# A sandwich layer on 8 cores: first stage with wv ahead of x, and passage to FFN1 without GpSimd arithmetic

## The chip, the cores and the metric

The kernel runs on the 8 NeuronCores of one Trainium2 chip. Each core computes one of the 8 batch rows by itself; nothing is exchanged. The metric is the device time in microseconds of the slowest core.

## The reference, cut to what matters

```python
x = x + layernorm(attn(layernorm(x)))        # x: (8, 2048, 2048) f32
x = x + layernorm(ffn(layernorm(x)))

# attn: q = x Wq^T (16 heads of 128), k, v = x Wk^T, x Wv^T (4 heads), rotary on q and k,
#       f(a) = elu(a) + 1, causal linear attention with the running state sum f(k) v^T
#       and the running sum of f(k) as denominator, then @ Wo^T
# ffn:  ternary weights q(w) = clip(round(w / (mean|w| + eps)), -1, 1), hidden size 5632
#       (sigmoid(x q(w1)^T) * (x q(w2)^T)) q(w3)^T
```

## The kernel before, in words

Tokens go in 16 tiles of 128. The stages follow one another on each core.

- First stage (`v_unit`). GpSimd (POOL) issues the loads of the 16 x tiles of 1 MB into 4 buffers; tile i is loaded when tile i-4 is normalized (`a_xn`). VectorE (DVE) takes statistics (`stat1`) and rescales (`norm1`), ScalarE (ACT) gives the reciprocal deviation (`rstd1`), TensorE (PE) transposes (`t1`), ACT evicts (`evict1`), PE multiplies by wv (`v_unit`, 16 matmuls), ACT copies (`copy_v`). Weights come over the "ring": 4 slots of 0.5 MB (128x1024 f32), loaded by SyncE (SP) in the order of the class `Pieces`. A slot is free again when ACT (casts of wv, wk, wq, wo, or a "gamma" piece) or DVE (a gamma piece) has used its piece. Gamma pieces are slices of w1 and w2 of which only the sum of absolute values is taken, for the threshold of the ternary weights. There are 176 of them, spread over the stages.
- Units: 80 units r of 16 matmuls (key and query projections), with rotary and elu on DVE and ACT, and the attention steps woven in from unit 22 on. Two or three ring pieces belong to each unit.
- Output projection: per tile i four products of 16 matmuls (b = 0 to 3), `copy_o`, the first normalization (`stat_o`, `aggr_o`, `rstd_o`, `neg_mean`, `x_bias`, `x1_tile`), the second (`rstd_x1`, `norm2`), transposes `t2`, and `evict2` to `xt`. At tile 11 the threshold is made. From tile 12 on the first strip of w1 and w2 becomes ternary in four pieces (`signs0` on ACT, `tern0` on DVE).
- FFN1: 88 units of 7 products of 8 matmuls (P1 to P7, a Winograd form of 2x2 blocks), 44 hidden blocks by 2 token spans. Strips of w1 and w2 are made ternary (`sign_a`, `sign_b` on ACT, `tern` on DVE) and combined (`sums`). The token side needs T1, T2, T3 (in place in `xt`) and N4: for the first span of 512 tokens they are made in `diffs`; N4 of the first span, and all four of 384 of the 512 columns of the second, by five subtractions on POOL. ACT takes snapshots of the products (`snap_s1`, `snap_z5`, `snap_u`), DVE combines them (`c12`, `c11`, `c22`), ACT applies the gates, DVE writes the hidden block (`hid1`, `hid2`). Units 0 and 1 are of the first span, 2 and 3 of the second.
- FFN2: 16 units v of 7 products of 22 matmuls, two tiles and half of the columns each. DVE makes `stage_sums` of the hidden tile for unit v+1 between the combinations of unit v. From v = 8 on the rows are finished (`finish`: statistics, deviation, `bias_d`, two additions, store).

Each engine works through its own list in the order written; the order between engines is by semaphores. So a wait in a list holds everything behind it. The lists of ACT and DVE in the passage to FFN1 are written out by hand: ACT has `sign_a(2), evict2(14), snap_s1(0), rstd_o(15), sign_b(2), x_bias(15), snap_z5(0), sign_a(3), snap_u(0), ...`, DVE has `sums(0)`, the statistics of tile 15, `tern(2), norm2(15), tern(3), sums(1), c12(0), c11(0), c22(0), ...`.

## Time and profile before

| | us |
|---|---|
| runs shown (3) | 2485.86, 2509.22, 2754.99; median 2509.22 |
| profiled execution | 2484.45 |
| its span on the slowest core (core 0) | 2482.9 |
| spans of all cores | 2471.0 to 2482.9 |
| busy in the span: PE | 2311.7 (93%) |
| DVE | 1608.5 (65%) |
| ACT | 1239.2 (50%) |
| POOL | 156.1 (6%) |
| moved by DMA | 526.54 MB, mean 212 GB/s |

The span is the time from the first to the last instruction of the slowest core in one profiled execution. Busy shares are means over stages with different limits; the rows below are by stage.

### The profile page before, as it was taken

What the parts mean: (1) busy time and instruction counts of PE and PEld (TensorE: products, weight loads), DVE (VectorE), ACT (ScalarE), POOL (GpSimd) and SP (SyncE); (2) the same over time, 40 slices, a digit from 0 to 9 for tenths busy, and PEclk for the clock granted to TensorE, in tenths of its full rate; (3) what the DMA queues carried; (4) which work ended last, traced back from release to release, by engine and by line L of the source; (5) the groups of instructions that cost most, each with busy time, mean ns of one, the idle gap of its engine ahead of it and who ended that gap; (6) DMA issues with size and microseconds to landing.
All of it is one profiled execution on the core that took longest, in us unless ns stands there. A gap on an engine that the chain in (4) does not pass through costs nothing.

```text
span 2482.9 us, 34104 instructions; the slowest of 8 cores (2471.0 to 2482.9 us)
## 1 busy us (share of the span) xinstructions
PE 2311.7 (93%) x11044; PEld 1047.6 (42%) x11044; DVE 1608.5 (65%) x2058; ACT 1239.2 (50%) x1599; POOL 156.1 (6%) x169
## 2 busy tenths in 40 slices
PE   4798999989997599999999999999999999999997
PEld 2443444434443244444444444444444444444443
DVE  5567888857675867777757888888875333325553
ACT  4755777875645355554656666666673000011222
POOL 0000000000000500000001011111110000000000
PEclk9899999999999799999999999999999999999998
DMA  8888888758743157776635666767665633257763
GB/s 276 260 244 246 260 266 269 243 195 267 242 155 134 51 193 242 246 235 245 229 136 197 219 233 217 238 216 235 221 233 179 212 128 115 95 213 256 258 244 142
DMA packets 95260, 526.54 MB, mean 212 GB/s; under 512 B 10544, under 2 KB 10672, under 8 KB 58992
## 3 DMA queue, kind: packets, MB, share of 16 engines
q1 hardware_dynamic: 71728, 405.60, 50.6%
q0 software_dynamic: 23360, 118.76, 13.8%
q8 instruction: 94, 1.54, 0.2%
q14 instruction: 78, 0.64, 0.1%
HBM read 439.12 MB, written 85.20 MB: 211 GB/s over the span
## 4 chain that ended last, share of the span: by engine, by line
PE 65%; DMA 10%; DVE 9%; issue 9%; ACT 7%; DVEq 0%; ACTq 0%; SPq 0%; POOLq 0%
PE psa L757 22%; PE psa L846 14%; PE psb L757 9%; PE psb L846 6%; DMA arena<-w1s 5%; PE psa L698 4%; PE psa L613 4%; PE psb L698 2%; DMA arena<-w2s 2%; PE psa L598 1%; DMA arena<-wv 1%; ACT arena L1039 1%; DMA arena<-wqk 1%; DVE arena L1194 1%; DVE arena L1334 1%
## 5 line engine op out<-in xcount | busy, mean ns | idle before, releaser
L757 PE MATMUL psa<-arena 128*128 128x512 f16 x3520 | 792.7, 380 | 39.7 <-ACT arena L1057 12.1
L757 PEld LDWEIGHTS psa<-arena 128*128 128x128 f16 x3520 | 341.7, 98 | 468.8 <-issue 71.0
L846 PE MATMUL psa<-arena 128*128 128x512 fp8e4 x1760 | 387.6, 381 | 5.6 <-DVE arena L1595 4.9
L757 PE MATMUL psb<-arena 128*128 128x512 f16 x1408 | 327.9, 381 | 16.8 <-DVE arena L1344 16.8
L613 PE MATMUL psa<-arena 128*128 128x512 bf16 x1280 | 311.5, 379 | 3.8 <-DVE arena L1236 3.8
L846 PEld LDWEIGHTS psa<-arena 128*128 128x128 f16 x1760 | 172.6, 98 | 215.5 <-issue 10.0
L757 PEld LDWEIGHTS psb<-arena 128*128 128x128 f16 x1408 | 138.3, 98 | 184.7 <-issue 20.6
L613 PEld LDWEIGHTS psa<-arena 128*128 128x128 bf16 x1280 | 121.0, 98 | 143.4 <-issue 14.0
L1039 ACT ACTIVATE arena<-arena 128x2048 f16<-128x2048 f32 x86 | 171.7, 1997 | 12.5 <-DVE arena L1334 12.5
L1031 ACT ACTIVATE arena<-arena 128x2048 f16<-128x2048 f32 x86 | 171.8, 1998 | 8.0 <-DMA arena<-w1s 8.0
L1529 DVE TENSOR_TENSOR arena<-arena 128x2816 f16<-128x2816 f16 (+1 forms) x64 | 97.4, 1529 | 116.5 <-DMA arena<-hids 98.8
L1070 ACT ACTIVATE arena<-arena 128x512 f32<-128x512 f32 x88 | 55.0, 625 | 214.0 <-DVE arena L1392 213.5
L698 PE MATMUL psa<-arena 128*128 128x512 bf16 x688 | 158.3, 384 | 1.3 <-DVE arena L1236 1.3
L846 PE MATMUL psb<-arena 128*128 128x512 fp8e4 x704 | 157.2, 379 | 0.0
L1334 DVE TENSOR_TENSOR arena<-arena 128x2048 f16<-128x2048 f16 x86 | 122.7, 1427 | 46.8 <-ACT arena L1039 45.9
L1419 DVE TENSOR_TENSOR arena<-psa,arena 128x512 f16<-128x512 f32 x88 | 60.8, 691 | 134.6 <-PE psa L757 134.0
L1048 ACT ACTIVATE arena<-arena 128x2048 bf16<-128x2048 f32 x44 | 88.3, 2006 | 89.9 <-DVE arena L1438 89.9
L1194 DVE BATCH_NORM_STATS2 arena<-arena 128x6 f32<-128x512 f32 x192 | 120.5, 677 | 18.4 <-DMA arena<-x 15.5
L899 ACT ACTIVATE arena<-arena 128x1024 f32<-128x1024 f32 x98 | 103.0, 1052 | 51.5 <-DMA arena<-w1s 36.8
L1190 DVE TENSOR_REDUCE arena<-arena 128x1 f32<-128x1024 f32 x78 | 94.6, 1213 | 37.2 <-DMA arena<-w1s 30.8
L846 PEld LDWEIGHTS psb<-arena 128*128 128x128 f16 x704 | 68.9, 98 | 83.1
L1438 DVE SCALAR_TENSOR_TENSOR arena<-arena 128x2048 fp8e4<-128x2048 f32 x44 | 103.2, 2346 | 0.0
(139 smaller groups left out, 2568.2 us busy)
## 6 DMA issues: line engine op xcount, KB each, us to landing
arena<-w3s SPq DMA_DIRECT2D x88, 1024.0 KB, 6.0
arena<-w1s SPq DMA_DIRECT2D x90, 512.0 KB, 6.0
arena<-w2s SPq DMA_DIRECT2D x90, 512.0 KB, 5.8
arena<-w1s SPq DMA_DIRECT2D x43, 1024.0 KB, 7.5
arena<-w2s SPq DMA_DIRECT2D x43, 1024.0 KB, 6.2
arena<-hids SPq DMA_DIRECT2D x13, 2816.0 KB, 12.2
arena<-x POOLq DMA_DIRECT2D x32, 1024.0 KB, 8.4
hids<-arena POOLq DMA_DIRECT2D x44, 512.0 KB, 7.6
```

What stands on the lines that cost most here:

```text
L613: mm = pe.matmul(bank(r % 3), w[:, 128 * d:128 * d + 128], xn_all[:, tb, d], start=(d == 0), stop=(d == 15))
L698: return pe.matmul(bank(BR[u % 6]), q_all[:, oc, 128 * i:128 * i + 128], wo_t[:, oc, 512 * b:512 * b + 512], start=(oc == 0), stop=(oc == 15))
L757: mm = pe.matmul(bank(dst), w[:, 128 * d:128 * d + 128], x(d), start=(first and d == 0), stop=(d == 7), skip_group_check=True)
L846: mm = pe.matmul(bank(dst), w, cb[sl][:, k], start=(first and k == 0), stop=(k == KP - 1), skip_group_check=True)
L899: act.activation(src, src, AF.Abs, accum_out=gcol[:, k:k + 1]).then_inc(r_act, 1)
L1031: act.activation(aw(hc, 2 * w, 2), land[SC.slot[n]], AF.Sign, bias=thr[:, 2 * w:2 * w + 1])
L1039: act.activation(sgn2, land[SC.slot[n]], AF.Sign, bias=thr[:, 2 * w + 1:2 * w + 2]).then_inc(c_sgn, 1)
L1190: dve.reduce_sum(gcol[:, k:k + 1], ring[n % 4], axis=AXL.X, apply_absolute_value=True).then_inc(r_dve, 1)
L1194: return dve.bn_stats(st_[:, 6 * b:6 * b + 6], src[:, 512 * b:512 * b + 512]).then_inc(s, 1)
L1334: dve.tensor_tensor(dst, dst, sgn2, OP.add).then_inc(c_q, 1)
L1438: dve.scalar_tensor_tensor(dst, land[SC.slot[n]], thr[:, 4:5], sgz, OP.is_gt, OP.subtract, saturate=False).then_inc(c_w3, 1)
L1529: ins = dve.tensor_tensor(own(n, k0, k1), a, b, op)
```

## The change

- First stage: the wk pieces belong to tiles 7 to 14 (before 4 to 11), and no gamma piece is in the stage; one more gamma piece goes to DVE in each odd unit from 68 on, the rest to the projection. The loads of x tiles 1, 2 and 3 wait for the casts of wv pieces 1, 3 and 5. SP waits for normalized tiles before the wk pieces, and loads the tables last. The first V product takes wv piece by piece. The lists of ACT, DVE and PE for the first two tiles are in that order.
- Projection: `t2(i - 2)` stands behind the first product of tile i (before `t2(i - 1)` behind the last). ACT has `x_bias` and `copy_o(i, 0)` ahead of `evict2`. The four pieces of the first strip are made at tiles 12 and 13, two each. The sum for the threshold is at tile 11.
- Passage: POOL has no arithmetic; the subtractions are on DVE (`n4_first`, `t1_second` to `n4_second`, in parts of 384 and 128 columns). Units 1 and 2 of FFN1 have the order P1, P2, P4 of the unit before, P5, P6, P3, P7. The waits of the first units are for single tiles and banks. `t2(14)` is inside unit 0. The lists of ACT and DVE are in a new order.
- FFN2: in unit 0 all four `stage_sums` of unit 1 come behind the combinations with P3 and P7.
- End: in unit 15 the last block is read from PSUM by the statistics and the addition, without a copy; bias, additions and stores go by halves of 1024 columns (`finish_last`).

The diff, cut (context, new names of semaphores and the split of `sums` into its four parts are left out):

```diff
...
-        for i in range(1, NT):
-            if 4 <= i < 12:
-                put(("x", i), "A", "wk", i - 4)
-            if i >= 6:
-                gamma(("x", i), "A")
+        for i in range(7, 15):
+            put(("x", i), "A", "wk", i - 7)
...
+                if r % 2:
+                    gamma(("u", r), "D")
...
             for i in range(1, NT):
-                if i == 8:
+                if i >= 7:
+                    sp.wait_ge(a_xn, min(i, 15) - 3)
+                if i == 15:
-                if i == 9:
...
             for r in range(2):
-                sp.wait_ge(y_st[r], 16 * 8)
+                sp.wait_ge(y_st[r], 16 * 9)
+                if 1 <= i <= 3:
+                    pool.wait_ge(r_act, PC.cast[("wv", 2 * i - 1)])
...
-            pool.wait_ge(b_u, 64)
-            pool.wait_ge(x_t, 12)
-            pool.tensor_tensor(n4q[0], xt[:, 8:16, 0:512], t2q[0], OP.subtract).then_inc(x_n, 1)
-            pool.wait_ge(b_xnt, 30)
-            lo, hi, w = slice(512, 896), slice(1536, 1920), slice(0, 384)
-            pool.tensor_tensor(t1q[1][:, :, w], xt[:, 0:8, hi], xt[:, 0:8, lo], OP.subtract).then_inc(x_g, 1)
-            pool.wait_ge(x_g, 1)
-            pool.tensor_tensor(t2q[1][:, :, w], xt[:, 8:16, hi], t1q[1][:, :, w], OP.subtract).then_inc(x_g, 1)
-            pool.tensor_tensor(xt[:, 0:8, hi], xt[:, 8:16, hi], xt[:, 0:8, hi], OP.subtract).then_inc(x_g, 1)
-            pool.wait_ge(x_g, 3)
-            pool.wait_ge(c_sgn, 2)
-            pool.tensor_tensor(n4q[1][:, :, w], xt[:, 8:16, lo], t2q[1][:, :, w], OP.subtract).then_inc(x_g, 1)
...
-                    pool.wait_ge(d_y, 4 * (v - 8) + 2 * r + 2)
-                    pool.dma_start(out=y[128 * t:128 * t + 128, :], in_=x1d[r]).then_inc(y_st[r], 16)
+                    if v < 15:
+                        pool.wait_ge(d_y, 4 * (v - 8) + 2 * r + 2)
+                        pool.dma_start(out=y[128 * t:128 * t + 128, :], in_=x1d[r]).then_inc(y_st[r], 16)
+                        continue
+                    for b in range(2):
+                        pool.wait_ge(d_y, 4 * (v - 8) + 4 * r + 2 * b + 2)
+                        pool.dma_start(out=y[128 * t:128 * t + 128, 1024 * b:1024 * b + 1024],
+                                       in_=x1d[r][:, 1024 * b:1024 * b + 1024]).then_inc(y_st[r], 16)
...
-                if i == 0:
-                    pe.wait_ge(r_act, PC.cast[("wv", 7)])
                 for d in range(16):
+                    if i == 0 and d % 2 == 0:
+                        pe.wait_ge(r_act, PC.cast[("wv", d // 2)])
-            t1(0)
-            for i in range(NT):
+            for i in range(2):
+                t1(i)
+                v_unit(i)
+            t1(2)
+            for i in range(2, NT):
...
-                if i == 1:
-                    pe.wait_ge(t_x, 64)
-                    pe.wait_ge(t_st, 60)
+                    if b == 0 and i >= 2:
+                        if i == 2:
+                            pe.wait_ge(t_x, 64)
+                            pe.wait_ge(t_st, 60)
+                        if i == 12:
+                            pe.wait_ge(g_thr, 1)
+                        t2(i - 2, (5, 6))
-                    pe.wait_ge(g_thr, 1)
-                t2(i - 1, (5, 6))
...
-                    pe.wait_ge(b_xnt, 30)
-                    pe.wait_ge(b_cp, 64)
+                    pe.wait_ge(b_xnt, 28)
+                    pe.wait_ge(b_cp, 61)
+                if u == 1:
+                    pe.wait_ge(b_cp, 62)
+                if u == 2:
+                    pe.wait_ge(b_xnt, 32)
...
                 if u == 2:
-                    pe.wait_ge(x_t, 16)
-                    pe.wait_ge(x_g, 4)
+                    pe.wait_ge(y_t1, 2)
...
+                if u == 2:
+                    pe.wait_ge(y_n4, 2)
+                if u == 2:
+                    pe.wait_ge(y_t2, 2)
...
+                if u == 2:
+                    pe.wait_ge(y_t3, 2)
-                p5(u)
-                if u >= 1:
+                if u in (1, 2):
+                    p2(u)
+                    p5(u)
+                else:
+                    p5(u)
+                    if u >= 1:
+                        p4(u - 1)
+                if u == 0:
+                    pe.wait_ge(b_cp, 64)
+                    t2(14, (2, 7))
...
-                p2(u)
+                if u not in (1, 2):
+                    p2(u)
...
+            act.activation(lnv2, eps_ln, AF.Ln)
+            use_pieces(("x", 0), 0, 2)
-            use_pieces(("x", 0))
-            for i in range(NT):
+            use_pieces(("x", 0), 2, 4)
+            evict1(0)
+            use_pieces(("x", 0), 4, 8)
+            rstd1(1)
+            evict1(1)
+            copy_v(0)
+            rstd1(2)
+            for i in range(2, NT):
-                if i >= 1:
-                    copy_v(i - 1)
-                if i >= 1:
-                    use_pieces(("x", i))
+                copy_v(i - 1)
+                use_pieces(("x", i))
...
-                             hv(bankh(((5, 6) if i < 15 else (2, 7))[half]))).then_inc(b_xnt, 1)
+                             hv(bankh(((5, 6) if i < 14 else (2, 7))[half]))).then_inc(b_xnt, 1)
...
+                x_bias(i - 1)
+                copy_o(i, 0)
-                x_bias(i - 1)
-                copy_o(i, 0)
-                if i >= 12:
-                    signs0(i - 12)
-            sign_a(2)
-            evict2(14)
+                if i in (12, 13):
+                    signs0(2 * (i - 12))
+                    signs0(2 * (i - 12) + 1)
+            rstd_o(15)
-            rstd_o(15)
-            sign_b(2)
+            snap_u(0)
+            sign_a(2)
+            sign_b(2)
+            rstd_x1(15)
-            snap_u(0)
-            rstd_x1(15)
+            evict2(14)
+            snap_s1(1)
+            snap_z5(1)
-            snap_s1(1)
-            snap_z5(1)
+            snap_u(1)
-            snap_u(1)
...
-                act.activation(x1d[r], x1d[r], AF.Identity, bias=nmr2[r]).then_inc(d_xb, 1)
+                for xh in ([x1d[r]] if n < 14 else [x1d[r][:, 0:1024], x1d[r][:, 1024:2048]]):
+                    act.activation(xh, xh, AF.Identity, bias=nmr2[r]).then_inc(d_xb, 1)
...
-                act.wait_ge(gp["P4"], v + 1)
-                act.copy(o2[v % 2][:, 1, 0], bank(PX[m % 3])).then_inc(d_cp, 1)
+                if v < 15:
+                    act.wait_ge(gp["P4"], v + 1)
+                    act.copy(o2[v % 2][:, 1, 0], bank(PX[m % 3])).then_inc(d_cp, 1)
...
-            stat1(0)
-            for i in range(NT):
+            for i in range(2):
+                stat1(i)
+                norm1(i)
+            stat1(2)
+            for i in range(2, NT):
-                use_pieces(("x", i))
...
-            def diffs(j):
-                q = 0 if j < 12 else 1
+            def diffs0(j):
-                w = slice(128 * (j % 4), 128 * (j % 4) + 128)
-                n = 3 * (j - 8) if j < 12 else 12
+                w = slice(128 * (j - 8), 128 * (j - 8) + 128)
+                n = 3 * (j - 8)
-                dve.tensor_tensor(t1q[q][:, :, w], xt[:, 0:8, hi], xt[:, 0:8, lo], OP.subtract).then_inc(x_t, 1)
+                dve.tensor_tensor(t1q[0][:, :, w], xt[:, 0:8, hi], xt[:, 0:8, lo], OP.subtract).then_inc(x_t, 1)
-                dve.tensor_tensor(t2q[q][:, :, w], xt[:, 8:16, hi], t1q[q][:, :, w], OP.subtract).then_inc(x_t, 1)
+                dve.tensor_tensor(t2q[0][:, :, w], xt[:, 8:16, hi], t1q[0][:, :, w], OP.subtract).then_inc(x_t, 1)
-                if j >= 12:
-                    dve.wait_ge(x_t, n + 3)
-                    dve.tensor_tensor(n4q[q][:, :, w], xt[:, 8:16, lo], t2q[q][:, :, w],
-                                      OP.subtract).then_inc(x_t, 1)
+            def n4_first():
+                dve.wait_ge(b_u, 64)
+                dve.wait_ge(x_t, 12)
+                dve.tensor_tensor(n4q[0], xt[:, 8:16, 0:512], t2q[0], OP.subtract).then_inc(x_n, 1)
+            def span1(g):
+                a, b = ((12, 15), (15, 16))[g]
+                return (slice(128 * (a - 8), 128 * (b - 8)), slice(128 * a, 128 * b),
+                        slice(128 * (a - 12), 128 * (b - 12)))
+            def t1_second(g):
+                lo, hi, w = span1(g)
+                dve.wait_ge(b_xnt, 30 + 2 * g)
+                dve.tensor_tensor(t1q[1][:, :, w], xt[:, 0:8, hi], xt[:, 0:8, lo], OP.subtract).then_inc(y_t1, 1)
+            def t2_second(g):
+                lo, hi, w = span1(g)
+                dve.wait_ge(y_t1, g + 1)
+                dve.tensor_tensor(t2q[1][:, :, w], xt[:, 8:16, hi], t1q[1][:, :, w], OP.subtract).then_inc(y_t2, 1)
+            def t3_second(g):
+                lo, hi, w = span1(g)
+                dve.wait_ge(y_t1, g + 1)
+                dve.tensor_tensor(xt[:, 0:8, hi], xt[:, 8:16, hi], xt[:, 0:8, hi], OP.subtract).then_inc(y_t3, 1)
+            def n4_second(g):
+                lo, hi, w = span1(g)
+                if g == 0:
+                    dve.wait_ge(c_sgn, 2)
+                dve.wait_ge(y_t2, g + 1)
+                dve.tensor_tensor(n4q[1][:, :, w], xt[:, 8:16, lo], t2q[1][:, :, w], OP.subtract).then_inc(y_n4, 1)
...
+                if i == 11:
+                    dve.wait_ge(r_act, NRA)
+                    dve.wait_ge(r_dve, NRD)
+                    dve.reduce_sum(gsum[:, 0:1], gcol[:, 0:88], axis=AXL.X)
+                    dve.reduce_sum(gsum[:, 1:2], gcol[:, 88:176], axis=AXL.X).then_inc(g_sum, 1)
...
-                if i == 10:
-                    dve.wait_ge(r_act, NRA)
-                    dve.wait_ge(r_dve, NRD)
-                    dve.reduce_sum(gsum[:, 0:1], gcol[:, 0:88], axis=AXL.X)
-                    dve.reduce_sum(gsum[:, 1:2], gcol[:, 88:176], axis=AXL.X).then_inc(g_sum, 1)
...
                 if 10 <= i <= 13:
-                    diffs(i - 2)
-                if i >= 12:
-                    tern0(i - 12)
-            sums(0)
+                    diffs0(i - 2)
+                if i in (12, 13):
+                    tern0(2 * (i - 12))
+                    tern0(2 * (i - 12) + 1)
+            sums(0, (0,))
+            sums(0, (1,))
+            sums(0, (2, 3))
...
-            norm2(15)
+            c22(0)
+            n4_first()
+            norm2(15)
-            c22(0)
+            t1_second(0)
-            diffs(15)
+            t1_second(1)
+            t2_second(0)
+            t2_second(1)
+            t3_second(0)
+            t3_second(1)
+            n4_second(0)
+            n4_second(1)
...
+            def finish_last(c21):
+                v, p = 15, FUN[15][1]
+                blocks = [[o2[1][:, 0, 0], o2[1][:, 0, 1]], [c21, o2[1][:, 1, 1]]]
+                def aggr(r):
+                    t = 2 * p + r
+                    dve.wait_ge(d_bn, 4 * v + 3 + r)
+                    dve.bn_aggr(mv[r], st2[:, 24 * t:24 * t + 24]).then_inc(d_st, 1)
+                def shift(r):
+                    dve.wait_ge(d_r, 15 + r)
+                    dve.tensor_scalar(nmr2[r], mv[r][:, 0:1], rstd[r], -1.0, OP.mult, OP.mult).then_inc(d_nm, 1)
+                def add(r, b):
+                    xv = x1d[r].rearrange("p (b h o) -> p b h o", b=2, o=512)
+                    dve.wait_ge(d_xb, 15 + 2 * r + b)
+                    dve.scalar_tensor_tensor(xv[:, b, 1], blocks[r][b], rstd[r], xv[:, b, 1],
+                                             OP.mult, OP.add).then_inc(d_y, 1)
+                    dve.scalar_tensor_tensor(xv[:, b, 0], o2p[:, r, b], rstd[r], xv[:, b, 0],
+                                             OP.mult, OP.add).then_inc(d_y, 1)
+                aggr(0)
+                shift(0)
+                dve.wait_ge(gp["P4"], v + 1)
+                at = 24 * (2 * p + 1) + 12
+                dve.bn_stats(st2[:, at:at + 6], c21).then_inc(d_bn, 1)
+                aggr(1)
+                dve.wait_ge(sp_ld, 16 * 8)
+                add(0, 0)
+                shift(1)
+                add(0, 1)
+                add(1, 0)
+                add(1, 1)
-                stage_sums(v + 1, 0)
-                stage_sums(v + 1, 1)
+                if v:
+                    stage_sums(v + 1, 0)
+                    stage_sums(v + 1, 1)
-                stage_sums(v + 1, 2)
+                if v:
+                    stage_sums(v + 1, 2)
-                stage_sums(v + 1, 3)
+                for n in ([3] if v else range(4)):
+                    stage_sums(v + 1, n)
+                if v == 15:
+                    finish_last(bank(PX[m % 3]))
+                    continue
```

## Rows read from the trace of the kernel before

**Rows 1.** Stages: length; busy us (instructions) of PE, PEld, DVE, ACT, POOL; clock; DMA share; GB/s
```profile
0.00:126.50 126.50, 76.39 (x513) 42.24 (x514) 65.52 (x102) 71.85 (x116) 8.80 (x20) 0.95 0.86 264
126.50:569.00 442.50, 409.44 (x1977) 180.95 (x1976) 339.48 (x603) 308.72 (x504) 2.10 (x4) 1.00 0.84 249
569.00:788.70 219.70, 211.53 (x1131) 100.83 (x1128) 151.04 (x217) 119.83 (x197) 14.27 (x27) 0.99 0.63 200
788.70:873.10 84.40, 43.36 (x193) 18.53 (x193) 57.23 (x40) 30.16 (x34) 34.82 (x6) 0.76 0.16 62
...
1925.30:1970.90 45.60, 40.70 (x179) 17.82 (x178) 16.89 (x20) 2.34 (x4) 1.61 (x2) 0.93 0.67 216
...
2465.40:2482.90 17.50, 0.33 (x2) 0.00 (x0) 6.05 (x7) 4.73 (x5) 1.06 (x2) 0.60 0.29 120
```
**Rows 2.** The same view, the middle of the first stage
```profile
60.00:100.00 40.00, 27.91 (x188) 15.16 (x186) 23.54 (x36) 25.44 (x43) 3.17 (x6) 0.83 0.98 283
```
**Rows 3.** Timeline, first stage: start, us, engine, line, operation, operands, [idle before, releaser]
```profile
34.25 1.04 ACT L917 CAST arena<-arena 128x1024 bf16<-128x1024 f32 x1 [0.21 <-DMA arena<-wv]
...
87.95 1.06 ACT L899 ACTIVATE arena<-arena 128x1024 f32<-128x1024 f32 x1 [6.06 <-DMA arena<-w1s]
...
114.17 1.06 PE L578 MATMUL psb<-arena 128*128 128x128 bf16 x16
...
118.52 1.06 PE L578 MATMUL psb<-arena 128*128 128x128 bf16 x16
```
**Rows 4.** Waits of PE, 788 to 900 us: us in total, times, longest
```profile
PE psb L757 <- DVE arena L1344: 16.8, 1, 16.8
PE psa L757 <- DVE arena L1334: 11.0, 1, 11.0
PE psa L757 <- ACT arena L1008: 10.2, 1, 10.2
```
**Rows 5.** Timeline, passage to FFN1, POOL and DVE
```profile
812.36 7.92 POOL L538 TENSOR_TENSOR arena<-arena 128x4096 f16<-128x4096 f16 x1
...
840.27 6.71 POOL L547 TENSOR_TENSOR arena<-arena 128x3072 f16<-128x3072 f16 x1 [0.20 <-POOL arena L544]
...
814.11 13.20 DVE L1334 TENSOR_TENSOR arena<-arena 128x2048 f16<-128x2048 f16 x1
...
886.98 1.22 DVE L1334 TENSOR_TENSOR arena<-arena 128x2048 f16<-128x2048 f16 x1
```
**Rows 6.** DMA issues, 0 to 130 us: count, size, median us to landing
```profile
arena<-cosd SPq DMA_DIRECT2D x1, 512.0 KB, 12.2
arena<-sind SPq DMA_DIRECT2D x1, 512.0 KB, 21.0
```
**Rows 7.** Waits of ACT, 126 to 260 us
```profile
ACT arena L899 <- DMA arena<-w1s: 25.6, 14, 4.5
```
**Rows 8.** Waits of PE, 572 to 790 us; then two timeline rows of one tile
```profile
PE psb L578 <- DVE arena L1308: 6.5, 6, 2.3
PE psb L578 <- DVE arena L1374: 2.0, 1, 2.0
...
745.64 1.91 ACT L1008 COPY arena<-psb 128x1024 f16<-128x1024 f16 x2
...
749.55 2.35 DVE L1294 SCALAR_TENSOR_TENSOR arena<-arena 128x2048 f32<-128x2048 f32 x1 [3.50 <-ACT arena L997]
```
**Rows 9.** Chain that ended last, FFN1: start, us, what
```profile
859.50 10.36 PE psa L757 x48
```
**Rows 10.** Costliest groups: busy us, mean ns, idle before
```profile
L1031 ACT ACTIVATE arena<-arena 128x2048 f16<-128x2048 f32 x86 | 171.8, 1998 | 8.0 <-DMA arena<-w1s 8.0
```
**Rows 11.** Timeline, FFN2's first unit
```profile
1952.67 3.36 DVE L1529 TENSOR_TENSOR arena<-arena 128x2816 f16<-128x2816 f16 x2 [20.80 <-DMA arena<-hids]
...
1959.02 12.01 PE L846 MATMUL psa<-arena 128*128 128x512 fp8e4 x44 [4.90 <-DVE arena L1595]
```
**Rows 12.** Timeline, end of the kernel
```profile
2475.59 1.28 DVE L1580 SCALAR_TENSOR_TENSOR arena<-arena 128x1024 f32<-128x1024 f32 x1
2477.43 0.53 POOL L568 DMA_DIRECT2D y<-arena  x1 [6.53 <-DVE arena L1580]
```

43 lines of the change are left out of this document (24 added, 19 removed).

## The prediction

> **What bounds the kernel now.** I read the table of stages first, then the waits of the engine that has the stage, then single rows. The table [rows 1] says where TensorE (PE) is not the clock of the kernel. It is busy 76.4 of the first 126.5 us, 409.4 of the 442.5 us that follow (queries, keys and attention, below "the units"), 211.5 of 219.7 us in the output projection, and only 43.4 of 84.4 us between the last projection product and the end of FFN1's third unit. At the start of FFN2 it has 40.7 of 45.6 us, and the last 17.5 us hold almost no PE work. FFN1 from 873 us on and FFN2 from 1971 us on are PE's own, and no edit touches their loops. So the change can earn in the first 126.5 us, in the 84.4 us, and a little in four other places.
>
> First stage: from 60 to 100 us the transfers are busy 98% at 283 GB/s and PE has only 27.9 of 40 us [rows 2]. This is a stage of bytes. ScalarE stands behind a ring piece for 6.1 us at 87.95, in front of the normalizing step that feeds PE [rows 3]. Its last tiles are PE's own: one every 4.35 us (114.17 to 118.52) [rows 3], until the end at 126.4.
>
> Passage to FFN1: PE waits 16.8, 11.0 and 10.2 us for single instructions [rows 4]. The first two are VectorE (DVE) instructions that a GpSimd (POOL) instruction overlaps: the 128x2048 f16 addition of line 1334 takes 13.20 us at 814.11 and 1.22 us at 886.98, where POOL is idle [rows 5]. POOL's five subtractions cover 812.4 to 847.0 us.
>
> **Part 1, first stage.** It now moves x 16.8 MB, wv 4.2, wk 4.2, tables and constants 1.2, together 26.4 MB. Ten gamma pieces (5.2 MB) leave it: six go to the units from 68 on, four to the projection. Two bounds for its end:
> - Bytes: 26.4 MB / 283 GB/s = 93 us, plus 3 us until the first transfer runs, is 96 us for the last x tile, which shares the queues with the tables. From its landing to the end of its V product I take 10 us (statistics, rescaling, transposes, eviction, product). That gives 106 us.
> - PE: the last wv cast came at 34.25 us with four x tiles beside it [rows 3]. Now x1 to x3 wait for casts 1, 3 and 5, so about 7.8 MB are in front of it: 3 + 27.6 = 31 us. The first product, paced piece by piece by wv, ends about 31.5. The next two tiles are serial, about 6 us each as an estimate, then 14 times 4.35 us: 104 us.
>
> I take the later, 106 us: 20 us gained. PE at 104 alone would make it 22; a rate 10% lower would make it 11.
> The waits added here: POOL's queue holds x2, x3 and x4 behind the wait for a wv cast, which costs nothing, since DVE could not finish tile 1 before ScalarE comes to it behind wv anyway. SP's queue now holds wk, then the tables and all later pieces behind the wait for normalized tiles. The tables used to take 12 and 21 us to land [rows 6]; issued at about 88 us they land at 100 to 109, and the first unit wants them at about 110. Cover is thin: without it, up to 3 us.
> A rule of the Trainium skill stands against my byte bound. The page "DMA: Bandwidth & Descriptors", section "Where 436 GB/s comes from", gives about 358 GB/s for each core as what HBM allows. By that figure the bytes would be through at 77 us and PE's 104 would hold, 2 us better. The rows show 283 GB/s at 98% busy, and I go by them.
>
> **Part 2, what the units make of it.** They are nearly bound by transfers too: in the first third ScalarE waits 25.6 us for gamma pieces [rows 7]. Before, the ring was full when they began and the transfers had had slack ahead of them (a share of 0.86 over the first stage, against 0.98 in its middle [rows 1, 2]). Now they begin straight behind a saturated queue, one or two pieces short, at about 2 us each. I take a loss of 2 us, with bounds 0 (a full ring) and 10 (four pieces short, and the tables late). The six extra pieces from unit 68 on cost DVE 1.2 us in every second unit, in a place where it has about a quarter of its time free (339.5 of 442.5 us busy [rows 1]): nothing; were it full, 7 us. First stage and units together: 18 us gained, 8 to 28.
>
> **Part 3, output projection.** PE waits 6.5 us in six places for the second normalization and 2.0 us for the thresholds [rows 8]. Both go: the transposes of tile i-2 now stand behind the first quarter of tile i, 3.45 us later than those of tile i-1 did, and the bias addition precedes the 1.91 us eviction, which lies inside the 3.50 us that DVE waits per tile [rows 8]. The paired signs of tiles 12 and 13 take DVE, as an estimate, 3 to 5 us beyond its old place; the new slack of 3.45 + 1.9 us covers most of that. I take 8 us gained (4 to 9). What is late next is the last tile's statistics, counted below as up to 2 us.
>
> **Part 4, passage to FFN1.** PE's work from the last projection product to the end of the third unit: 20 products of 8 matmuls, 1.73 us each by the 10.36 us of 48 [rows 9], and two transposes of 0.9 us (4.35 less 3.45): 36.4 us. It took 84.4, so 48 are lost: 38.0 in the three waits, the rest in smaller waits and in stretches at 1.2 GHz behind them (the granted clock of the stage is 0.76).
> After the change, from the end of the projection as 0:
> - Ternary piece 0 is ready, so product P1 starts at once. P5 needs the first sum (0.7 us behind the end). P6, P3, P2 and P7 follow snapshots of 0.6 us; the bias addition of tile 15 (2.0 us) sits in front of the second snapshot and costs PE about 1.5 us. First unit done at about 12.
> - The second unit's P1 wants the addition of strip 2: two signs of 2 us [rows 10] behind the snapshots at 7, then 1.2 us on DVE: 12 to 13. Its P5 wants strip 3: signs until 15.5, addition, first sum: 17.5, which P1, P2 and the first unit's P4 cover. P7 stands behind a table load and two gates: about 1 us.
> - The third unit wants tile 15 transposed and evicted (26 us, about when PE comes to it), then T1, T2, T3 and N4 of the second span. These eight subtractions, for which DVE's 1.22 us per 2048 gives 1.8 us for 3072 columns and 0.7 for 1024, are 10 us, and N4 of the first span 2.4 us. They are interleaved so that P5, P6, P7 and P4 each find theirs done 0.5 to 3 us ahead.
>
> That sums to 39.5 us with 3 us of small waits: 45 us gained. If DVE's queue slips by its whole slack it is 35; if nothing waits, 48. The cover of the DVE work is PE's own order (P2 and P4 ahead of P5).
>
> **Part 5, FFN2's first unit.** PE waits 4.90 us for a combination that is queued behind a sum, which waits 20.8 us for the hidden tile from memory; the next 44 matmuls take 12.01 us where 44 x 0.216 is 9.5 [rows 11]. Moving the sums behind the combinations takes both: 7 us. Next late is the hidden tile itself: it lands at about 1952.6, PE wants it for P1 of the next unit at 1958.7, and the first sum at 1963. Bounds 4.9 and 7.4.
>
> **Part 6, end.** The last two additions end at 2476.87 and the last store is issued at 2477.43, 5.5 us before the end of the span [rows 12]. PE ends at 2465.4. Now the statistics read PSUM directly (done at 2466.4), the second tile's variance is through at 2467.8 behind the first tile's halved bias, and DVE does eight half-size additions of 0.7 us in four pairs, bound by the bias halves: last pair done at about 2472.3. The last 0.5 MB leaves behind three others at 1.3 us intervals, 1.8 us of traffic each; I take 4.6 us to land. End at 2477: 6 us gained (4 to 7).
>
> **Sum.** 18 + 8 + 45 + 7 + 6 = 84 us. The profiled execution took 2484.45 us for a span of 2482.9. 2484.5 - 84 = 2400.5. It is the lowest of the runs shown (2485.86 lowest, median 2509.22), and I predict against it.
>
> **The rivals.**
> - The byte queue only moves (0.12). If the units are bound by the ring throughout, what the first stage gains is given back as pieces arrive late: 5 instead of 18, so 2414 us. For it: DMA share 0.84 over the units with 33 us of PE idle [rows 1]. Against: 5.2 MB really move to where the share is lower.
> - DVE becomes the passage's bound (0.14). It takes five long instructions from POOL, and each DVE instruction ahead of a combination holds PE. If the second span's subtractions come one PE product late each and the signs' chain slips, 10 to 12 us: 2412.
> - The transfers give more (0.08): ring full at the units, first stage at PE's bound, 28 to 30 instead of 18: 2389.
> - The passage doesn't get what it is meant to (0.03). If DVE's 13.20 us came from its operands and not from POOL beside it, only the 10.2 us and some of the clock return: 35 less, 2436. Against: 1.22 us for the same form a little later.
> - Slower (0.01). One place: the 4-slot ring of the units. 193 pieces in 442.5 us are 2.29 us a piece, 9.2 us a slot. Should the late tables and x tiles leave a queue from which landing never recovers, each of 199 pieces costs more. It turns slower by over 2% (past 2534) once the units lose 136 us, 0.68 us a piece, a slot cycle of 11.9 us: 2540. Nothing but the first stage shows such landing times, with x tiles in the queue that the units don't have.
> - Otherwise my forecast (0.62).
>
> **How the numbers follow.** Forecast 2400. The range takes in the bounds of parts 1, 2 and 4 and the first four rivals: 2380 to 2438. 2% of 2484.5 is 50 us, about what a measurement of this kernel can tell from none, so faster means under 2434.8: all but part of the fourth rival, the slower one and unnamed mishaps. Faster 0.94, same 0.05, slower 0.01.
>
> **What would show it.** V products end at 103 to 112 us with transfers over 95% busy; first wait for a piece in the units earlier than before. No PE wait of over 2 us in the projection. DVE's line 1334 instructions at 1.2 us throughout, POOL without arithmetic, no PE wait of over 3 us behind the projection, and 38 to 44 us where 84.4 stood. No 4.9 us wait in FFN2's first unit. Span end 11 to 13 us behind PE's last matmul. The forecast is wrong if the units' PE idle time grows by more than 10 us, or if PE waits for the second span's subtractions.

## The result, and the profile after

| | before | after |
|---|---|---|
| median of 5 runs, us | 2509.22 | 2408.74 |
| lowest and highest, us | 2485.86, 2754.99 | 2399.72, 2690.9 |
| profiled execution, us (slowest core's span) | 2484.45 (2482.9) | 2408.74 (2407.2) |
| granted clock, least and most of the cores | 0.980, 0.984 | 0.993, 0.995 |

The ratio of after to before is 0.9649, with a 95% interval of 0.9608 to 0.969. It, like every mean over executions below, is made from executions in which neither half of the chip had its clock reduced; both medians of the table are taken over all executions, so they are not to be divided. The forecast was 2400, range 2380 to 2438.

The slowest core's stages after the change, to be read against [rows 1]. The columns are length; busy us (instructions) of PE, PEld, DVE, ACT, POOL; granted clock; DMA share; GB/s. In order: first stage, units, projection, the passage to the end of FFN1's third unit and one product more, the same passage without that product, FFN2's first unit, and the last 11.6 us.

```profile
0.00:109.10 109.10, 77.42 (x512) 41.19 (x513) 65.27 (x102) 61.84 (x97) 8.79 (x20) 0.94 0.82 262
109.10:514.10 405.00, 374.88 (x1813) 165.31 (x1810) 322.07 (x572) 284.05 (x466) 0.00 (x0) 1.00 0.87 255
514.10:770.10 256.00, 245.96 (x1296) 117.18 (x1296) 175.79 (x256) 151.14 (x244) 16.37 (x31) 0.99 0.69 223
770.10:811.10 41.00, 39.02 (x201) 17.76 (x200) 37.04 (x46) 28.07 (x32) 0.54 (x1) 1.00 0.27 103
770.10:809.50 39.40, 37.42 (x194) 17.08 (x193) 35.55 (x44) 26.84 (x30) 0.54 (x1) 1.00 0.28 107
1862.40:1903.10 40.70, 40.70 (x190) 18.46 (x189) 16.87 (x20) 2.93 (x5) 1.61 (x2) 1.00 0.82 289
2395.60:2407.20 11.60, 0.00 (x0) 0.00 (x0) 6.20 (x11) 3.83 (x6) 2.13 (x4) 0.68 0.45 182
```

The passage is the row to look at. Its length was 84.4 us with PE busy 43.36 in 193 matmuls at a granted clock of 0.76 [rows 1]; the same work now takes 39.4 us with PE busy 37.42 at 1.00. The same matmuls take less busy time at the higher clock, so part of the waits was paid twice, once as a wait and once as slower work behind it. FFN2's first unit shows no idle time of PE at all (40.70 of 40.7, with eleven matmuls more in the row than in [rows 1]), where 4.9 us were idle and the clock was 0.93. The split between units and projection is set elsewhere than in [rows 1] (there 569.00 us, here the start of the first projection product), so those two rows are compared only in the table below.

The whole table, as means over all eight cores of each profiled execution, in us. A stage is counted from the last matmul start of the stage before to its own; "V end" is the start of the last matmul of the first stage. I use this table to compare stages, since single cores differ by up to 20 us in span.

| kernel | V end | units | projection | FFN1 | FFN2 | tail | span |
|---|---|---|---|---|---|---|---|
| before | 125.1 | 392.4 | 262.0 | 1139.0 | 540.1 | 17.6 | 2476.3 |
| after | 107.5 | 396.9 | 254.7 | 1091.1 | 532.7 | 12.7 | 2395.6 |
| e1_first | 107.7 | 398.2 | 263.8 | 1139.4 | 540.3 | 17.3 | 2466.7 |
| e2_passage | 127.3 | 392.7 | 254.5 | 1091.5 | 540.2 | 17.6 | 2423.8 |
| e3_ends | 126.4 | 395.7 | 262.0 | 1138.9 | 532.7 | 12.7 | 2468.4 |
| e4_dve | 125.7 | 391.7 | 262.1 | 1114.9 | 540.2 | 17.6 | 2452.2 |
| e5_idle_pool | 108.7 | 397.0 | 255.0 | 1107.0 | 532.7 | 12.5 | 2412.8 |
| e6_first2 | 106.3 | 398.9 | 255.0 | 1091.4 | 532.7 | 12.6 | 2396.8 |
| e7_pieces | 109.1 | 394.8 | 254.3 | 1091.0 | 532.7 | 12.5 | 2394.3 |
| e8_gammas | 119.7 | 397.4 | 254.4 | 1090.7 | 532.7 | 12.6 | 2407.4 |
| e9_after | 109.0 | 397.8 | 254.6 | 1091.2 | 532.7 | 12.9 | 2398.2 |
| e10_moved | 114.8 | 399.3 | 263.6 | 1139.0 | 540.9 | 17.3 | 2474.8 |
| e11_late | 108.3 | 385.2 | 260.9 | 1090.8 | 532.7 | 12.3 | 2390.2 |
| e12_both | 106.5 | 392.0 | 261.4 | 1091.4 | 532.7 | 12.6 | 2396.5 |

FFN1, FFN2, tail and projection repeat within 1 us between kernels that have the same code there. The first two columns don't: over the four kernels that share both stages with before, the sum of the two lies between 517.4 and 522.1. A difference of 2 us there is not to be told from none.

The row of before is low besides. Its profiled execution has a mean span of 2476.3 us; the 32 executions of before that were run beside e1 to e12 lie between 2477.4 and 2491.1, with a mean of 2483.1. The eight executions of after (five of them e9's) lie between 2394.0 and 2398.2, with a mean of 2396.2. So the change saves 86.9 us in the mean span, about what the ratio says, and the table shows 6 us less of it. The stages that repeat are not touched by this; what is missing belongs to before's first stage and units.

Of the 80.7 us between the two rows, FFN1 has 47.9, the first stage 17.6, FFN2 7.4, the projection 7.3, the tail 4.9, and the units take 4.5 back.

PE is busy 2305.8 us in all, 96% of the span.

Most of FFN1's gain is in the passage: from the last projection matmul to the last one of the third unit the mean over the cores went from 85.6 to 39.0 us, 46.6 less, and the rest of FFN1 from 1053.4 to 1052.1.

More views of after, on core 1. First the timeline of DVE in the passage (start, us, engine, line, operation, operands, idle time before and its releaser). Line 1391 is before's line 1334, the one of 13.20 us in [rows 5].

```profile
781.77 1.16 DVE L1391 TENSOR_TENSOR arena<-arena 128x2048 f16<-128x2048 f16 x1
...
783.45 2.28 DVE L1355 TENSOR_TENSOR arena<-arena 128x4096 f16<-128x4096 f16 x1
786.48 1.22 DVE L1391 TENSOR_TENSOR arena<-arena 128x2048 f16<-128x2048 f16 x1 [0.75 <-ACT arena L1065]
...
799.68 1.75 DVE L1370 TENSOR_TENSOR arena<-arena 128x3072 f16<-128x3072 f16 x1
```

The additions are at 1.2 us, and the subtraction of 4096 columns that POOL did in 7.92 us [rows 5] takes DVE 2.28. PE's waits from 750 to 850 us (us in total, times, longest), against 16.8, 11.0 and 10.2 in [rows 4]. The second of them still lies in the projection, ahead of the transposes at 758.89:

```profile
PE psa L759 <- DVE arena L1402: 2.6, 2, 2.2
PE psb L575 <- DVE arena L1338: 2.1, 1, 2.1
PE psa L759 <- DVE arena L1391: 0.7, 1, 0.7
```

Then the last stretch of the timeline. The last addition ends at 2401.99 and the last store is issued at 2402.54, 4.7 us before the end of the span; PE's last sums are read out of PSUM at 2395.34. It is the chain that was forecast.

```profile
2395.34 0.70 DVE L1679 BATCH_NORM_STATS2 arena<-psa 128x6 f32<-128x512 f32 x1 [0.83 <-PE psa L866]
...
2401.24 0.75 DVE L1672 SCALAR_TENSOR_TENSOR arena<-arena 128x512 f32<-128x512 f32 x1
...
2402.54 0.53 POOL L564 DMA_DIRECT2D y<-arena  x1 [0.79 <-DVE arena L1672]
```

### The profile page after: what moved, and what is told of

Its sections match the earlier page's. It is cut to its first block, busy times and chain, and to the rows that moved or that the text cites. A ratio compares the mean times of both kernels' runs of the same rounds, so it can differ in the third digit from the quotient of the medians.

```text
span 2407.2 us, 34133 instructions; the slowest of 8 cores (2386.2 to 2407.2 us)
## 1 busy us (share of the span) xinstructions
PE 2305.8 (96%) x11044; PEld 1045.4 (43%) x11044; DVE 1595.8 (66%) x2074; ACT 1233.9 (51%) x1587; POOL 122.9 (5%) x166
## 4 chain that ended last, share of the span: by engine, by line
PE 67%; DMA 10%; DVE 8%; issue 8%; ACT 6%; DVEq 0%; ACTq 0%; SPq 0%; POOLq 0%
PE psa L759 23%; PE psa L866 15%; PE psb L759 9%; PE psb L866 6%; PE psa L698 5%; DMA arena<-w1s 4%; PE psa L613 3%; PE psb L698 3%; DMA arena<-w2s 2%; DMA arena<-x 2%; DMA arena<-wqk 2%; DVE arena L1222 1%; ACT arena L1065 1%; ACT arena L919 1%; ACT arena L937 1%
## 5 line engine op out<-in xcount | busy, mean ns | idle before, releaser
L866 PE MATMUL psa<-arena 128*128 128x512 fp8e4 x1760 | 385.2, 379 | 0.7 <-ACT arena L1190 0.7
L613 PEld LDWEIGHTS psa<-arena 128*128 128x128 bf16 x1280 | 121.5, 98 | 144.0 <-issue 15.3
L1391 DVE TENSOR_TENSOR arena<-arena 128x2048 f16<-128x2048 f16 x86 | 104.8, 1219 | 47.6 <-ACT arena L1065 47.2
L1218 DVE TENSOR_REDUCE arena<-arena 128x1 f32<-128x1024 f32 x85 | 103.0, 1212 | 42.4 <-DMA arena<-w1s 32.5
L919 ACT ACTIVATE arena<-arena 128x1024 f32<-128x1024 f32 x91 | 95.6, 1052 | 45.4 <-DMA arena<-w1s 33.5
```

What stands on the lines that cost most here:

```text
L613: mm = pe.matmul(bank(r % 3), w[:, 128 * d:128 * d + 128], xn_all[:, tb, d], start=(d == 0), stop=(d == 15))
L866: mm = pe.matmul(bank(dst), w, cb[sl][:, k], start=(first and k == 0), stop=(k == KP - 1), skip_group_check=True)
L919: act.activation(src, src, AF.Abs, accum_out=gcol[:, k:k + 1]).then_inc(r_act, 1)
L1218: dve.reduce_sum(gcol[:, k:k + 1], ring[n % 4], axis=AXL.X, apply_absolute_value=True).then_inc(r_dve, 1)
L1391: dve.tensor_tensor(dst, dst, sgn2, OP.add).then_inc(c_q, 1)
```

## The experiments

The first three split the change by place. The next two ask what made the passage long. The rest are about the first stage and the units, where the forecast missed.

**e1_first: the first stage alone.** Before, with the new loads, pieces and orders of the first stage, and the sum of the gammas at tile 11 as the later pieces demand.

```diff
+        for i in range(7, 15):
+            put(("x", i), "A", "wk", i - 7)
...
+                if r % 2:
+                    gamma(("u", r), "D")
```

> The kernel before with the first stage's part alone (order of wv, x, wk and tables, gamma pieces moved, threshold sum at tile 11). If the parts are independent: the last V matmul starts at about 107.5 us on the mean of the cores (before 125), the units lose 3 to 5 us of it, the whole is 12 to 14 us shorter than before. If the first stage's gain were only lent, because the same pieces wait on the same ring later, the whole is within 5 us of before. If the gain hangs on the passage's new lists (DVE free earlier), it is under 8 us.

2477.2 us, ratio 0.9938 (0.9921 to 0.9955). V end 107.7 as in after, 17.4 less; units +5.8 on before's row. Without the new projection the later pieces also cost 1.8 us there. The row is 9.6 us below before's, but e1's four executions have a mean span of 2466.5 where the thirteen of before beside them have 2482.7: 16.2 us less. That the units give a third back is therefore a reading of two single executions, and the executions as a whole don't show it.

**e2_passage: projection and passage alone.** All of parts 3 and 4, nothing else.

```diff
-            pool.tensor_tensor(n4q[0], xt[:, 8:16, 0:512], t2q[0], OP.subtract).then_inc(x_n, 1)
...
+            n4_first()
+            norm2(15)
...
+                        t2(i - 2, (5, 6))
```

> The kernel before with the projection's and the passage's part alone (no POOL arithmetic, new lists, transposes of tile i-2). Theory of independent parts: projection 7 us and passage 48 us shorter, the whole 53 to 56 us below before. Rival: part of the 48 us belongs to the changed first stage or end (other DMA timing); then the whole gains under 45 us.

2433.54 us, ratio 0.9782 (0.9753 to 0.981): 47.5 us less in FFN1 and 7.5 in the projection. Neither needs the first stage. The mean span is 52.5 us less between the two rows, and 57.2 over the executions (2425.5 in four, against the same 2482.7).

**e3_ends: FFN2's first unit and the end alone.**

```diff
-                stage_sums(v + 1, 0)
-                stage_sums(v + 1, 1)
+                if v:
+                    stage_sums(v + 1, 0)
+                    stage_sums(v + 1, 1)
...
+                    finish_last(bank(PX[m % 3]))
```

> The kernel before with FFN2's first unit and the last tile's end alone. Theory: 7.4 us from the 4.9 us wait and the slow matmuls behind it, 4.9 us at the end, together 12.3 us. Rival: the hidden tile for the second unit comes late instead and takes back the 7.4 us; then 5 us in all.

2484.62 us, ratio 0.9956 (0.9942 to 0.997). The stages show 7.4 and 4.9 us, 12.3 together; the rows' mean spans show 7.9, because this execution's first two stages came out 4.6 us longer than before's, with the same code in them. Over six executions the mean span is 2470.2, 12.5 less than before's 2482.7, as the stages say. The rival, a late hidden tile that takes the 7.4 back, did not come.

**e4_dve: only the engine of five subtractions.** Before, in all its old orders, but with POOL's five subtractions put into DVE's queue.

```diff
-            pool.tensor_tensor(n4q[0], xt[:, 8:16, 0:512], t2q[0], OP.subtract).then_inc(x_n, 1)
...
+            dve.tensor_tensor(n4q[0], xt[:, 8:16, 0:512], t2q[0], OP.subtract).then_inc(x_n, 1)
```

> The kernel before with POOL's five subtractions moved to DVE, every other order as it was (one behind the second normalization of tile 15, four behind the first unit's hidden block). Theory that POOL beside DVE makes DVE's 13.2, 7.0, 7.0 and 6.3 us: the same instructions take 1.2, 1.3, 1.2 and 0.7 us, DVE gains 30 us and pays 9 us for the work, PE's waits of 16.8 and 11.0 us shrink to under 5 us together, the passage is 20 to 30 us shorter, and the rest of the 48 us is the order of the lists. Rival, that the operands or the moment make DVE slow: the long instructions stay and the whole is the same or slower by up to 9 us.

2472.64 us, ratio 0.991 (0.9889 to 0.993), and FFN1 24.1 us less (over four executions the mean span is 25.9 less): half of the passage's gain, from handing work to an engine that was already the one PE waited for. The timeline of its DVE (core 2; line 1322 is the 13.20 us line of before):

```profile
819.64 1.16 DVE L1322 TENSOR_TENSOR arena<-arena 128x2048 f16<-128x2048 f16 x1
...
824.17 1.22 DVE L1322 TENSOR_TENSOR arena<-arena 128x2048 f16<-128x2048 f16 x1
```

And its PE waits around the passage: the 16.8 and 11.0 us of [rows 4] are gone, the 10.2 us for ACT stands to the tenth. That one belongs to the order of the lists, which this kernel left alone.

```profile
PE psa L745 <- ACT arena L996: 10.2, 1, 10.2
...
PE psb L745 <- DVE arena L1332: 2.6, 1, 2.6
PE psa L745 <- ACT arena L1050: 2.2, 1, 2.2
PE psa L745 <- DVE arena L1312: 2.1, 1, 2.1
```

**e5_idle_pool: after, with POOL busy for nothing.** Five subtractions of 128x2048 f16 on POOL behind the last normalized tile; their results go to free memory and are used by nobody (ACT waits for them only where it next writes that memory).

```diff
+            for n in range(5):
+                if n:
+                    pool.wait_ge(x_g, n)
+                pool.tensor_tensor(idle_t, xt[:, 8:12, 0:512], xt[:, 12:16, 0:512], OP.subtract).then_inc(x_g, 1)
```

> The changed kernel with five subtractions of 2048 f16 columns on POOL whose result nobody uses, from tile 15's first normalization on, into memory that is free there. No engine waits for them until FFN1's hidden block 19. Theory that POOL's arithmetic beside DVE is what costs: DVE's instructions with two inputs in memory beside them take 4 to 8 us where they took 0.7 to 2.3, and the passage (41 us) grows by 15 to 30 us. Rival, that the passage was gained by the order of the lists alone: nothing changes, 0 to 2 us.

2422.24 us, ratio 0.9712 (0.9684 to 0.9739), FFN1 15.9 us more than after's. POOL's five first, one by one, then DVE, on core 2:

```profile
777.24 4.09 POOL L544 TENSOR_TENSOR arena<-arena 128x2048 f16<-128x2048 f16 x1
781.47 4.88 POOL L544 TENSOR_TENSOR arena<-arena 128x2048 f16<-128x2048 f16 x1
786.48 5.91 POOL L544 TENSOR_TENSOR arena<-arena 128x2048 f16<-128x2048 f16 x1
792.54 4.84 POOL L544 TENSOR_TENSOR arena<-arena 128x2048 f16<-128x2048 f16 x1
797.52 4.31 POOL L544 TENSOR_TENSOR arena<-arena 128x2048 f16<-128x2048 f16 x1
```
```profile
776.23 2.47 DVE L1229 BATCH_NORM_STATS2 arena<-arena 128x6 f32<-128x512 f32 x4
...
778.99 3.42 DVE L1398 TENSOR_TENSOR arena<-arena 128x2048 f16<-128x2048 f16 x1
782.34 0.68 DVE L1473 TENSOR_TENSOR arena<-psa,arena 128x512 f32<-128x512 f32 x1
782.94 5.55 DVE L1362 TENSOR_TENSOR arena<-arena 128x4096 f16<-128x4096 f16 x1
788.41 5.06 DVE L1398 TENSOR_TENSOR arena<-arena 128x2048 f16<-128x2048 f16 x1
793.58 4.35 DVE L1409 TENSOR_TENSOR arena<-arena 128x1024 f16<-128x1024 f16 x1
797.85 4.54 DVE L1411 TENSOR_TENSOR arena<-arena 128x1024 f16<-128x1024 f16 x1
802.31 0.68 DVE L1414 TENSOR_TENSOR arena<-arena 128x1024 f16<-128x1024 f16 x1
```

POOL's five end at 781.33, 786.35, 792.39, 797.38 and 801.83. The five of DVE's f16 instructions that start inside them end at 782.41, 788.49, 793.47, 797.93 and 802.39, which is 1.1, 2.1, 1.1, 0.55 and 0.56 us behind those ends: about what the same instructions take alone (1.22, 2.28, 1.22, 0.68 and 0.68). So an instruction of 0.68 us takes 4.4 or 4.5, and one of 1.2 takes 3.4 or 5.1. It is not a slowdown by a factor; it is waiting for the other engine's instruction to end, and then the usual time. POOL waits in its turn: less the time for which a DVE instruction still runs inside them, its second to fifth take 3.9 us each, the first 4.09. The statistics at 776.23 and the addition with a PSUM operand at 782.34 keep their 2.47 and 0.68 us. The Trainium skill, page "SBUF — State Buffer", section "🔬 SBUF: two separate sides", describes an exclusive lock on the port pair that the two engines share, held for a whole instruction, which a DVE instruction in a 2-port mode or with two SBUF inputs wants against a GpSimd instruction that reads SBUF; these end times agree, the addition with one input from PSUM too.

The kernel before had the same in its own order, on core 0:

```profile
820.24 5.98 POOL L541 TENSOR_TENSOR arena<-arena 128x3072 f16<-128x3072 f16 x1
826.36 6.79 POOL L543 TENSOR_TENSOR arena<-arena 128x3072 f16<-128x3072 f16 x1
...
827.23 7.00 DVE L1308 TENSOR_SCALAR arena<-arena 128x2048 f16<-128x2048 f32 x1
```

The addition of 13.20 us [rows 5] starts inside POOL's subtraction of 7.92 us and ends at 827.31, 1.09 us behind the end of the next one (826.22): it lost the turn once and waited for two. Why it lost it no run shows. The instruction behind it is tile 15's second normalization, with a single input in SBUF; it waited too, 7.00 us where after has 1.34 for it.

**e6_first2: transposes and normalization of x1 earlier.** After, with tile 1's transposes inside tile 0's product, and its normalization ahead of wv's last pieces on ACT and DVE.

```diff
+                    if i == 0 and d == 12:
+                        t1(1)
...
-            use_pieces(("x", 0), 4, 8)
+            use_pieces(("x", 0), 4, 6)
             rstd1(1)
+            use_pieces(("x", 0), 6, 7)
```

> The changed kernel with tile 1's deviation taken behind wv piece 5 and its transposes inside the first V product, and tile 2's transposes ahead of the second product. Theory that the first stage is PE's chain (serial first tiles, then 4.35 us a tile), not bytes: its end comes 4 to 5 us earlier (103 of 107.5), and the x loads 5 to 7, which stood behind tile 1's normalization, leave 4 us earlier. Rival of the prediction on record, that bytes bound it: the end stays within 1 us.

2404.41 us, ratio 0.9646 (0.9618 to 0.9673): after's. The third V product (line 597 here, 595 in after) starts earlier, but V end moves by 1.2 us. The second and third products of after (core 1) and of e6 (core 0):

```profile
37.57 5.40 PE L595 MATMUL psa<-arena 128*128 128x512 bf16 x16 [1.31 <-ACT arena L949]
...
46.09 3.62 PE L595 MATMUL psa<-arena 128*128 128x512 bf16 x16
```
```profile
36.60 5.25 PE L597 MATMUL psa<-arena 128*128 128x512 bf16 x16
...
42.58 3.62 PE L597 MATMUL psa<-arena 128*128 128x512 bf16 x16
```

Between these two cores 3.5 us are won at the third product; over the six cores of each whose records are whole its start moves from 45.6 to 43.6 us, 2.0 earlier. V end comes at 106.3, where after and the other executions with its first stage (e1, e5, e7, e9) have 107.5 to 109.1. That is more than the 1 us of the rival that bytes bound the stage and less than the 4 to 5 us that were expected of PE's chain alone. DVE waits for x tiles 6.5 us in all behind 36 us in e6, 5.9 in after (means of the cores), so bytes are close behind PE in both; which of the two holds the last microseconds this run doesn't tell.

**e7_pieces: the six pieces out of the units.** After, without a piece for DVE from unit 68 on; six tiles of the projection take one more each.

```diff
-                if r % 2:
-                    gamma(("u", r), "D")
...
-            gamma(("b", i), "ADA")
+            gamma(("b", i), "ADAD" if i < 6 else "ADA")
```

> The changed kernel with the six gamma pieces that DVE got in the odd units from 68 on moved to the projection (a second DVE piece in tiles 0 to 5). Theory: they cost the last twelve units 1.7 us (59.5 against 57.8), so the units are 1.7 us shorter and the rest of their loss stays. If DVE in the projection has no room, the projection takes it back. Rival, that the whole loss of 4.5 us in the units comes from these pieces: 4 to 5 us.

2421.0 us, ratio 0.9677 (0.964 to 0.9715), its interval over that of after. From the rotation matmul of the 68th unit to that of the 80th, as a mean of six cores, the kernels with the six pieces take 59.5 us (after, e1, e5, e6, e9: 59.1 to 59.7), those without 57.6 (before, e2, e3, e4, e7, e8: 57.4 to 57.8): 1.9 us for six pieces. The projection pays nothing for its six (254.3 against 254.7).

**e8_gammas: the pieces back in the first stage.** After with its load order, but the ten gamma pieces stay ahead of the units, as in before.

```diff
-        for i in range(7, 15):
-            put(("x", i), "A", "wk", i - 7)
+        for i in range(1, NT):
+            if 7 <= i < 15:
+                put(("x", i), "A", "wk", i - 7)
+            if i >= 6:
+                gamma(("x", i), "A")
...
-                if r % 2:
-                    gamma(("u", r), "D")
```

> The changed kernel with the ten gamma pieces back in the first stage (from tile 6 on, as before), wv ahead of x as changed. If the stage is near its byte bound, 31.6 MB at 283 GB/s end at 115 and the V products 10 us behind, 120 to 125 us against 107.5, and the units get back at most 4 us. If PE's chain binds with room, the end is at 108 to 112 and the whole is the same as the changed kernel.

2421.48 us, ratio 0.9701 (0.9667 to 0.9735). V end is 12.2 us later. On core 6 its first stage is filled:

```profile
20.00:60.00 40.00, 27.77 (x178) 14.25 (x176) 26.39 (x42) 18.81 (x33) 4.23 (x8) 0.83 0.85 286
60.00:100.00 40.00, 29.76 (x198) 15.89 (x196) 27.36 (x42) 28.07 (x49) 2.64 (x5) 0.88 0.96 293
```

5.2 MB at the 283 GB/s of [rows 2] are 18.5 us of transfers, and they cost 12.2: after's first stage has, as an estimate, some 6 us of unused transfer time, where a stage bound by its bytes would have none. The mean span over three executions is 2406.2, 10.0 more than after's 2396.2.

**e9_after, e10_moved, e11_late, e12_both.** e9 is after again, for comparison on the same chip. e10 is before with only the pieces moved (and, as they demand, the sum for the threshold at tile 11):

```diff
-            if i >= 6:
-                gamma(("x", i), "A")
...
+                if r % 2:
+                    gamma(("u", r), "D")
```

e11 is after with 17 pieces fewer ahead of unit 68 and more behind it, and e12 is e11 with e6's order:

```diff
-                if r % 2:
-                    gamma(("u", r), "D")
-            elif r >= LAG and r % 2:
-                gamma(("u", r), "ADA")
+                gamma(("u", r), "D")
...
-            gamma(("b", i), "ADA")
+            gamma(("b", i), "ADAD")
```

> The changed kernel once more, so that the versions beside it stand against it on the same chip. Ratio 0.963 to 0.967; V products' last start 107 to 109 us, the rotation matmul of unit 68 at 441 us on the mean of the cores.

> The kernel before with the ten gamma pieces alone moved out of the first stage (six to the units from 68 on, four to the projection); the order of wv, x, wk and tables is as before. Theory from the runs so far (68th unit at 455 to 460 us in the four versions with ten pieces more ahead of it, at 441 to 444 in those without, wherever the V products ended): the bytes ahead of unit 67 set its time, so here too it comes at 441 to 444, and the whole is 10 us shorter than before, as much as with the new order of wv and x. Rival, that the order of wv and x is what earns: the 68th unit at 450 or later and the whole within 5 us of before.

> The changed kernel with 17 more gamma pieces taken from the units ahead of 68: DVE gets one in every unit from 68 on and a second one in each projection tile up to 10. Theory of bytes ahead of unit 67: 1.57 us a piece, up to 27 us less at unit 67, until PE's own work binds (PE has about 20 us of idle time there), so 14 to 22 us less, of which 2 us go for the pieces from 68 on; the whole 10 to 18 us below the changed kernel. Rival, that DVE in the projection is full with four pieces a tile: the projection grows by 5 to 15 us and eats it.

> The version with 17 more late pieces and, on top, tile 1's transposes inside the first V product. If bytes ahead of unit 67 no longer bind, an earlier end of the V products (1.2 us measured before) is kept this time: 1 to 3 us below the version with the late pieces alone. If bytes still bind: the same as that version.

The times for unit 68 in these expectations are V end plus the mean length of 67 units; the rotation matmul of the 68th unit, used from here on, lies 6 to 10 us later for every kernel.

| rotation matmul of the 68th unit, profiled executions, us | pieces as before | pieces moved |
|---|---|---|
| loads and orders as before | 464.3 (before, e2, e3, e4) | 457.1 (e10) |
| new loads and orders | 463.5 (e8) | 449.0 (after, e1, e5, e6, e7, e9) |

By this table new orders alone give 0.8 us, moved pieces alone 7.2, both 15.3, as if neither paid in full without the other. The mean spans over all executions don't bear that out:

| edit | without, us (executions) | with, us (executions) | gain |
|---|---|---|---|
| pieces moved, old orders | 2484.1 (8, before) | 2475.0 (2, e10) | 9.1 |
| pieces moved, new orders | 2406.2 (3, e8) | 2396.2 (8, after) | 10.0 |
| both, in the kernel before | 2482.7 (13, before) | 2466.5 (4, e1) | 16.2 |

The pieces are worth the same with either order, within a microsecond or two of scatter, and about 7 us are left for the orders (16.2 less 9.1; the orders alone were not run in the kernel before). So nothing shows that one edit needs the other. The first table misleads because the profiled executions of before, e2, e3 and e4 lie 3.7 us below the means of their kernels' executions, and e8's 1.2 above. For e10 itself, with a median of 2642.49 us over six executions, only the two of 2482.63 and 2482.13 us enter, too few for a ratio. It was expected to be 10 us below before and to equal the new orders; the first came out within a microsecond, the second did not (9.1 against e1's 16.2).

e9: 2403.72 us, 0.9641 (0.9622 to 0.9661). e11: 2402.87, 0.9625 (0.9601 to 0.9649). e12: 2407.15, 0.9637 (0.9614 to 0.9659). In e11 the units are 11.7 us shorter than after's, and the projection, which now has the pieces, is 6.2 longer; the mean span is 5.4 less (4.9 over four executions, against e9's five on the same chip), but the ratios overlap. It was expected to save 10 to 18 us; the rival, that the projection grows by 5 to 15 us, is what came. e12 was to gain 1 to 3 us on e11 if bytes no longer bound; it is not below e11. None of these ratios is shown to beat after's.

## Why the prediction was right, and where it missed

The time was right (2400 against 2408.74, inside the range; the lowest run had 2399.72), and the large step behind it too. One thing about the time is luck. 2400 is 84 us off before's profiled execution of 2484.45 us, the quickest of before's (the 32 beside the experiments have 2487.13 or more, median 2491.9); a start some 7 us low and a saving 3 us too small partly offset each other. Step by step, with the means of the table:

- **Passage, 45 forecast, 45.0 measured** from slowest core to slowest core (84.4 [rows 1] to 39.4, where the working gave 39.5), 46.6 on the mean of the cores, and 47.9 with the rest of FFN1. e4 and e5 show the cause from both sides: POOL's arithmetic beside DVE costs 24.1 us in before, and POOL work that nobody waits for costs 15.9 in after. The other 23.4 (47.5 of e2 less 24.1) come with the rest of e2's edit, the order of the lists above all; the 10.2 us wait for ACT [rows 4] stays in e4 and is gone in after. No run takes these orders apart. The rival that DVE becomes the bound did not happen: the longest PE wait for DVE behind the projection is 2.2 us, where up to 3 us was foreseen. The rival that operands make the addition slow fell with e4.
- **Projection, 8 forecast, 7.3 measured.** After has no PE wait from 545 to 755 us. Of the waits of [rows 8] one for the second normalization stays, 2.07 us at 758.89, where the prediction had none over 2.
- **FFN2's first unit, 7 forecast, 7.4 measured**, in after and in e3: the upper bound. PE never waits there, and DVE, which stood 20.80 us for the hidden tile in [rows 11] with the combinations behind it, now does those as PE's products come and waits 0.71 us for the tile:

```profile
1887.86 3.35 DVE L1600 TENSOR_TENSOR arena<-arena 128x2816 f16<-128x2816 f16 x2 [0.71 <-DMA arena<-hids]
```

- **End, 6 forecast, 4.9 measured.** Slowest core to slowest core it is 5.2. The chain of DVE is as worked out (additions of 0.75 us in pairs), but it takes 6.7 us from the last statistics at 2395.34 to the end of the last addition at 2401.99, and the last half megabyte 4.7 us, where I had 4.6.
- **First stage and units, 18 forecast; 13.1 between the two profiled executions, 18 to 19 over all of them.** The 86.9 us saved over all executions less 67.5 in the other four stages leave 19.4, if those stages repeat in every execution as they do in the profiled ones; e1's 16.2, with the 1.8 that its projection lost, are 18.0. So the sum held, but the working behind it did not, in three places, and that it comes out all the same is luck. The first is the first stage's bound: I said that bytes end it, at 106 us, two behind PE. V end came at 107.5, so its own gain was 17.6 and not 20, and by another mechanism; the transfers were to be over 95% busy, and their share over the stage is 0.82. In after the second product starts at 37.57 and takes 5.40 us, the third starts at 46.09, where my two serial tiles of 6 us gave about 44; from there PE has fourteen products of about 4.4 us. PE was busy 2.62 of the 6 us from 30 to 36 us; the granted clock was 0.50 there, 0.57 in the next 6 us and then 1.00:

```profile
30.00:36.00 6.00, 2.62 (x18) 1.76 (x18) 3.10 (x5) 1.95 (x4) 0.53 (x1) 0.50 0.71 249
36.00:42.00 6.00, 4.69 (x16) 1.67 (x14) 5.79 (x11) 2.81 (x7) 0.50 (x1) 0.57 0.48 175
42.00:48.00 6.00, 4.66 (x46) 3.02 (x45) 5.79 (x11) 4.40 (x7) 0.56 (x2) 1.00 0.66 210
48.00:60.00 12.00, 10.82 (x80) 5.96 (x79) 8.85 (x13) 6.80 (x14) 1.18 (x3) 1.00 0.98 289
```

  From 36 to 48 us the transfers run at a share of 0.48 and 0.66: the buffer of x5 comes free only when tile 1 is normalized, and that stands behind wv's last pieces on ACT. POOL's queue shows it, 11.36 us idle ahead of the issue (core 1):

```profile
34.80 0.53 POOL L529 DMA_DIRECT2D arena<-x  x1 [11.36 <-DVE arena L1235]
```

  e8 confirms slack in the transfers, and e6 that with an earlier third product V end comes 1 to 3 us earlier. So the two bounds were close, as forecast, and the one that I took for the earlier was the later. The second place is the sentence that the wait of x2 to x4 for wv "costs nothing". It looked at what DVE would do with tile 1, and not at the queue: the load of x5 stands behind tile 1's normalization, so the queue is half empty for 12 us. In e6 the issue comes at 28.94 on core 0 instead of 34.80, and V end 1 to 3 us earlier. What holding x2 to x4 costs by itself no run shows.
- **The units' loss, 2 forecast, 4.5 between the profiled executions, and near none by all of them** (17.6 of V end, which is known from profiled executions alone, against the 18 to 19 of both stages). 1.9 us are the six pieces from unit 68 on, the third place, which I had put at nothing, "in a place where DVE has a quarter of its time free": a mean share over the units was used for single places. e7 takes these back, and the other kernels compared there agree. Whether anything was lost ahead of unit 68 is not shown. On the slowest core ACT's waits for ring pieces there rise from 53.2 us (before, 126 to 461 us) to 64.2 (after, 109 to 448 us), but e7, with the same code ahead of unit 68 as after, has 52.5 on its own slowest core (110 to 450 us). The rival that the byte queue only moves would have given back 13 us and did not come. That bytes still hold these units is what e11 shows, which lightens the queue by 17 pieces and makes the units 11.7 us shorter.

The sum: 13.1 + 7.3 + 47.9 + 7.4 + 4.9 = 80.6 of 84 between the two profiled executions in the mean span, and 86.9 over all executions; from slowest core to slowest core 75.7, because the slowest core of after was 11.6 us above the mean of its cores, that of before 6.6. The forecast had no term for that spread. The three parts add up: over their executions e1, e2 and e3 save 16.2, 57.2 and 12.5 us of the mean span, together 85.9, and after 86.9.

That PE's bound and not the bytes' would hold is also what I had worked out from the 358 GB/s per core that the Trainium skill states (page "DMA: Bandwidth & Descriptors", section "Where 436 GB/s comes from"). No stretch read here shows that rate; the most was 317 GB/s at a share of 0.96, in e6 on core 0 from 20 to 40 us, and after still moved 269 GB/s from 60 to 109 us, so its bytes were not through at the 77 us that the page's figure gave.

```profile
20.00:40.00 20.00, 12.94 (x57) 6.17 (x56) 13.27 (x22) 9.25 (x15) 2.10 (x4) 0.66 0.96 317
```

## What to carry to other kernels

Before trusting a duration on the engine that everybody waits for, look at what another engine does beside it: an instruction that takes 13.20 us in one place and 1.22 in another names its neighbour, and five long subtractions cost less on the loaded engine than on the idle one next to it. Before an effect of a few microseconds is read off one execution against another, look how far the executions of one kernel lie apart: here the traced one of before was 7 us quicker than the mean of 32 others, which turned a gain of 18 to 19 us into 13 and made two edits look as if each needed the other. A free share of an engine's time over a long stage says nothing about one place in it; six instructions of 1.2 us that "fit into the free quarter" cost 1.9 us.

## What the runs showed of the hardware

- DVE and POOL did not share but took turns by whole instructions: f16 additions with both inputs in SBUF ended 0.55 us (1024 columns) and 1.1 us (2048) behind the end of POOL's instruction, so that 0.68 us became 4.54 and 1.22 became 5.06 (e5), and 13.20 in before, through two of POOL's instructions. The normalization with a single SBUF input went from 1.34 to 7.00 (before). An addition with a PSUM input (0.68) and the statistics (2.47) kept their time.
- POOL took 4.1 to 5.9 us for each of e5's 128x2048 subtractions, 3.9 to 4.1 without the share of it in which DVE's instruction ran, and DVE 1.22 us for that size where POOL was idle.
- A stretch of waiting was paid again in the clock: the second V product took 5.40 us where the granted clock was 0.57 and the third 3.62 at 1.00; the passage rose from 0.76 to 1.00 once its waits were gone, and the mean granted clock of the cores from 0.980 to 0.984 before to 0.993 to 0.995 after.
